# A two-layer decoder on eight cores: the first layer by row tiles, and no products of zeros in the second tile's norm chain

**Trace summary.** How to read it: one execution, slowest core, us unless ns; L and a number is a source line. 1 busy time by engine, 2 the same in 40 slices (tenths; PEclk the granted TensorE clock), 3 DMA queues, 4 the chain that set the end, 5 groups by cost and what they waited for, 6 DMA issues and landing times.

```text
span 170.0 us, 2417 instructions; the slowest of 8 cores (163.1 to 170.0 us)
## 1 busy us (share of the span) xinstructions
PE 154.8 (91%) x774; PEld 117.5 (69%) x777; DVE 122.5 (72%) x292; ACT 92.9 (55%) x260; POOL 80.7 (47%) x74
## 2 busy tenths in 40 slices
PE   6898879999999798899999999999999999999940
PEld 2275759899977346665888888888888888784410
DVE  4098978989546997869679977797696755107693
ACT  3028959758715855045466363667949488811401
POOL 6913994493994003900001947499988360600000
PEclk9999999999999999988888888888888888888885
DMA  6888989920176740000000000000000000000000
GB/s 94 262 208 222 261 298 327 337 78 4 27 124 218 271 104 0 0 0 2 4 0 0 0 0 0 0 4 4 0 0 0 0 0 0 4 0 0 0 2 31
DMA packets 9548, 12.26 MB, mean 72 GB/s; under 512 B 1048, under 2 KB 7872, under 8 KB 9280
## 3 DMA queue, kind: packets, MB, share of 16 engines
q1 hardware_dynamic: 9392, 11.98, 24.7%
q10 hardware_dynamic: 144, 0.13, 0.2%
HBM read 11.95 MB, written 0.16 MB: 71 GB/s over the span
## 4 chain that ended last, share of the span: by engine, by line
PE 62%; DVE 27%; ACT 3%; DMA 3%; issue 2%; SPq 1%; DVEq 0%
PE sc L360 27%; PE work L360 13%; PE ov L360 11%; PE tp L364 7%; DMA first<-in_w_qk 3%; PE tp L360 3%; DVE neg_max L1057 2%; DVE wide L1044 2%; DVE stats L995 1%; DVE wide L1264 1%; DVE qk_rot L1034 1%; DVE rope_b L1372 1%; DVE inner L1257 1%; DVE turn L1027 1%; DVE turn L1022 1%
## 5 line engine op out<-in xcount | busy, mean ns | idle before, releaser
L1610 POOL TENSOR_TENSOR drive<-drive,wide 128x512 f32<-128x512 f32 x8 | 10.2, 1274 | 34.5 <-DVE drive L1123 34.5
L856 ACT ACTIVATE probs<-sc,neg_max 128x256 f32<-128x256 f32 x32 | 14.9, 470 | 19.3 <-DVE neg_max L1394 19.3
L360 PE MATMUL sc<-second,first 128*128 128x256 f32 x64 | 21.9, 455 | 0.6 <-DVE first L1377 0.6
L360 PE MATMUL sc<-w_o,inner 128*128 128x256 f32 x64 | 19.5, 437 | 0.0
L1603 POOL TENSOR_TENSOR drive<-du,wide 128x1024 f32<-128x1024 f32 x8 | 18.8, 2362 | 0.5
L1394 DVE TENSOR_REDUCE neg_max<-sc 128x2 f32<-128x512 f32 x16 | 11.0, 685 | 10.2 <-PE sc L360 10.2
L360 PE MATMUL work<-x3T,w_q 128*128 128x256 f32 x64 | 17.3, 423 | 0.0
L360 PE MATMUL ov<-first,v 128*128 128x256 f32 x56 | 17.1, 436 | 0.0
L360 PEld LDWEIGHTS sc<-second,first 128*128 128x128 f32 x64 | 12.6, 223 | 5.2 <-issue 2.5
L360 PEld LDWEIGHTS work<-x3T,w_q 128*128 128x128 f32 x64 | 13.7, 214 | 2.3
L728 ACT ACTIVATE probs<-probs,inv 128x256 f32<-128x256 f32 x32 | 14.4, 502 | 0.0
(11 more groups left out here) (260 smaller groups left out, 342.2 us busy)
## 6 DMA issues: line engine op xcount, KB each, us to landing
w_q<-in_w_q SPq DMA_DIRECT2D x1, 2048.0 KB, 13.9
w_o<-in_w_o SPq DMA_DIRECT2D x1, 2048.0 KB, 18.7
wide<-rows_scratch SPq DMA_DIRECT2D x4, 512.0 KB, 10.9
wide<-rows_scratch SPq DMA_DIRECT2D x4, 256.0 KB, 11.0
first<-in_w_qk SPq DMA_DIRECT2D x2, 256.0 KB, 4.6
w_f<-in_w_f SPq DMA_DIRECT2D x2, 256.0 KB, 7.3
w_k<-in_w_k SPq DMA_DIRECT2D x1, 512.0 KB, 9.3
w_v<-in_w_v SPq DMA_DIRECT2D x1, 512.0 KB, 13.1
```

What stands on the lines that cost most here:

```text
L360: return pe.matmul(out_, lhsT, rhs, start=first, stop=last)
L856: ins = nc.scalar.activation(probs1[:, h % 3, t, :], bk.ap[:, t * T:(t + 1) * T], ACT.Exp, bias=neg_max1[:, h, t:t + 1], accum_out=sums1[: ...
L1610: g.tensor_tensor(st, st, c_rep[:, k, :, :], ALU.mult).then_inc(pool_step, 1)
```

**Starting point.**

- median of 3 runs: 172.17 us (171.85 to 176.77)
- profiled execution: its own time: 171.82 us
- profiled execution: span of its slowest core (core 4): 170.0 us
- spans of cores 0 and 1, granted clock: 163.1 and 164.4 us, 0.991 and 0.988
- spans of cores 2 to 7, granted clock: 169.4 to 170.0 us, 0.880 to 0.886
- core 4, TensorE / VectorE / ScalarE / GpSimd busy: 154.8 / 122.5 / 92.9 / 80.7 us
- granted clock of core 4 from 66 to 70 us, and from 70 to 74 us: 1.00, 0.81

**Reference program.**

```python
# layer 0
q, k, v = split(x @ Wqkv.T); 16 heads of 16          # rotary on q and k
a = softmax(q @ k.T / 4 + causal_mask) @ v            # mask: key index > query index is -inf
x = layernorm(x + a @ WO.T)
att = softmax((x_ctx @ Wq.T + bq) @ (x_ctx @ Wk.T + bk).T)
x = layernorm(x + x @ att.T)                          # "ctx_out" in the kernel
xn = x / sqrt(mean(x * x) + 1e-8)                     # ternary linear layer ("quant", "ffn")
gamma = mean(abs(weight)); w_t = clip(round(weight / (gamma + 1e-8)), -1, 1)
s = max(abs(xn)) / 127; xq = clip(round(xn / (s + 1e-8)), -127, 127)
x = layernorm(x + (xq @ w_t.T) * gamma * s + bias)
# layer 1: attention with 16 query heads of 128 over 4 key heads, layernorm,
#          a state-space scan over ctx (gated by x), layernorm,
#          a product in float8, layernorm
```

**Change tried.**

- The first layer's attention runs over units. Units 0 to 3 are four heads of row tile 0 each (128 keys); units 4 to 11 are two heads of row tile 1 each (256 keys). Each unit fills one PSUM bank of 512 columns, two banks rotate instead of three, and one reduction takes a unit's maxima.
- Only tile 0 is rotated and split before the first unit; tile 1 follows beneath units 0 and 1. The load of xT comes in two parts.
- Tile 0's norm chain runs beneath units 4 to 11. Tile 1's chain follows the last unit, with tile 0's residual and third norm between its steps.
- The float8 weights move from the first layer's pipeline to steps 10 to 16 of the second layer's. `f8_w`, `conv_in`, `conv` and `tap` share one new buffer.
- Of the products of zeros, the 7 before the first transposes and the two runs of 15 in the norm chain are gone.

```diff
-WARM = {"loads": 8, "rope": 7, "rows": 1, "quant": 15, "ffn": 15, "end": 15, "float8": 10}
+WARM = {"loads": 8, "rope": 7, "rows": 1, "quant": 0, "ffn": 0, "end": 15, "float8": 10}
...
+AT0 = {"energy": 1, "ctx_max": 1, "ctx_exp": 2, "ctx_norm": 3, "scales": 3, "ctx_T": 4, "silu": 5, "weights": 6,
+       "norm": 5, "attn_T": 6, "attn_out": 7, "r1_T": 8, "ctx_out": 9, "quant": 10, "tern": 10, "ssm_x": 10, "xq_T": 11, "ffn": 12, "ssm_dt": 12}
+FLOAT8 = 10
...
+def unit(u):
+
+    return (0, range(4 * u, 4 * u + 4)) if u < QUADS else (1, range(2 * (u - QUADS), 2 * (u - QUADS) + 2))
...
# TensorE
-            ctx_qk()
-            ssm_in()
-
-            pe.wait_ge(s_w["early"], 16)
-            keep_warm("rope")
-            pe.wait_ge(split0, 2 * TT)
-            for p in range(3):
-                qk_transposes(p)
-            for s in range(H + LAG_V):
-                if s < H:
+
+            pe.wait_ge(s_w["early"], 16)
+            for j in range(2):
+                qk_transposes(0, j)
+            ctx_qk()
+            ssm_in()
+            for s in range(STEPS0):
+                if s < UNITS0:
                     scores_a(s)
...
-            rows_first("attn_out", x_in)
-            chain_T("attn_T", attn0, attn0_ready)
-            rows_add("attn_T", attn0T, w_o0)
...
+            rows_first(1)
+            attn_rows_T(1)
+            attn_out_a(1)
+            r1_rows_T(1)
+            keep_warm("rows")
+            rows_add(1, "r1_T", "ctx_out", r1T, xattnT)
+            x3_rows_T(0)
 
             keep_warm("quant")
-            chain_T("xq_T", xq0, xq0_ready)
...
+            xq_rows_T(1)
+            ffn_a(1)
             keep_warm("ffn")
-            chain_T("x3_T", x3, x3_ready)
+            x3_rows_T(1)
...
# VectorE
-            for t in range(TT):
-                rope_0(t)
+            rope_0(0)
+            rope_sum(0)
             low_0(0)
-            low_0(1)
             dve.wait_ge(s_w["late"], 16)
...
-            attn_norm_a()
+            attn_norm_a(1)
             second_tile("attn_T", attn0T)
+            residual_3(0)
             drain(row_bank[1], "attn_out", r1[:, 1, :], row_bank[1].ap[:, 0:D])
             second_tile("r1_T", r1T)
-            stats_1()
-            stats_2()
-            quant_0()
-            with_bias(0)
+            norm_3(0)
+            stats_1(1)
+            stats_2(1)
+            quant_0(1)
+            with_bias(1)
             second_tile("xq_T", xq0T)
-            with_bias(1)
...
+            residual_3(1)
+            norm_3(1)
             second_tile("x3_T", x3T)
...
+                if s == FLOAT8:
+                    float8_scales()
+                if 0 <= s - FLOAT8 < 7:
+                    float8_weights(s - FLOAT8, s - FLOAT8 + 1)
```

More of the change, by code:

```diff
@@ L250, in decoder_kernel @@
         over = sb("over", [P, 3])
-        heads0 = [[f"head{h}" for h in range(H) if h % 3 == r] for r in range(3)]
+        units = [[f"unit{u}" for u in range(UNITS0) if u % 2 == r] for r in range(2)]
         heads1 = [[f"b_head{h}" for h in range(H) if h % 2 == r] for r in range(2)]
-        work = [bank("work0", ["ctx_qk", "energy", "ctx_T", "ssm_x", "ssm_dt", "attn_out", "ctx_out",
-                               "ffn", ("q0", 2)] + [f"q{p}" for p in range(2, PAIRS)] + [f"out{h}" for h in OUT_APART] + ["ffn_c"]),
-                bank("work1", [("attn_1", 0), "q1"])]
@@ L259, in decoder_kernel @@
[L259 to L262, removed]
+        work = [bank("work0", ["ctx_qk", "energy", "ctx_T", "attn_T", "r1_T", "ssm_x", "xq_T", "ssm_dt", "x3_T",
+                               ("q0", 2)] + [f"q{p}" for p in range(2, PAIRS)] + [f"out{h}" for h in OUT_APART] + ["ffn_c"]),
+                bank("work1", ["attn_1", "q1"])]
@@ L263, in decoder_kernel @@
+        sc = [bank("sc0", ["qk0"] + units[0] + ["attn_out", "ctx_out", "ffn"] + heads1[0]),
+              bank("sc1", ["qk1"] + units[1] + heads1[1] + ["end"]),
+              bank("sc2", ["ssm_in"] + [f"qkT1_{j}" for j in range(QUADS)] + ["tern", ("rstd", 2), "k23", ("wo", 0)])]
+        tp = [bank("tp0", [("qkT0_0", 2), "qkT0_2"] + units[0] + ["v1_0"]
                    + [f"b_head{h}" for h in range(0, H, 2)] + [("gate_T", 0)]),
-              bank("tp1", ["qkT1", "qkT4", "qkT7"] + [f"head{h}" for h in range(1, H, 2)] + ["attn_T", "r1_T", "tern_T", "xq_T", "x3_T", "v1_1"]
+              bank("tp1", ["qkT0_1", "qkT0_3"] + units[1] + ["attn_T", "r1_T", "xq_T", "x3_T", "v1_1"]
@@ L265, in decoder_kernel @@
                    + [f"b_head{h}" for h in range(1, H, 2)] + ["xq_T_c"])]
-        ov = bank("ov", ["v", ("attn_0", 0), "gamma", "k0", "k1"] + [f"out{h}" for h in range(H) if h not in OUT_APART])
-        row_bank = [work[0], sc[0]]
+        ov = bank("ov", ["v", "attn_0", "attn_out", "ctx_out", "ffn", "k0", "k1"] + [f"out{h}" for h in range(H) if h not in OUT_APART])
+        row_bank = [ov, sc[0]]
+        rowT_bank = [work[0], tp[1]]
+        attn_bank = [(ov, "attn_0"), (work[1], "attn_1")]
@@ L348, in _ @@
             sp.wait_ge(rows_stored, 32)
-            sp.wait_ge(sc[(H - 1) % 3].full, sc[(H - 1) % 3].filled(f"head{H - 1}"))
+            sp.wait_ge(sc[(UNITS0 - 1) % 2].full, sc[(UNITS0 - 1) % 2].filled(f"unit{UNITS0 - 1}"))
             for g in range(GROUPS):
@@ L415, in ctx_T @@
                 wait_free(work[0], "ctx_T")
-                transposes(work[0].ap, tiles_T(xattn), ident).then_inc(work[0].full, 1)
+                transposes(work[0].ap, blocks_T(xattn), ident).then_inc(work[0].full, 1)
             def ssm_x():
@@ L453, in qk_transposes @@
+                for n in range(KD):
+                    ins = mm(sc[2].ap[:, D + n * P:D + (n + 1) * P], ones[:, :], gdiag[:, n, :], True, True)
+                ins.then_inc(sc[2].full, 1)
+            def qk_transposes(t, j):
+                bk, job = qkT_bank[t][j], f"qkT{t}_{j}"
+                pe.wait_ge(split0, 2 * t + 2)
+                wait_free(bk, job)
                 blocks = [qk_split[:, t, c, 2 * p:2 * p + 2, :, :].rearrange("p h s d -> p (h s d)")
-                          for c in range(2) for t in range(TT)]
+                          for p in (2 * j, 2 * j + 1) for c in range(2)]
@@ L455, in qk_transposes, with scores_a @@
                 transposes(bk.ap, blocks, ident).then_inc(bk.full, 1)
[L457 to L461, removed]
+            def scores_a(u):
+                t, heads = unit(u)
+                bk, width = sc[u % 2], (t + 1) * P
+                j = heads[0] // 4
+                pe.wait_ge(qkT_bank[t][j].free, qkT_bank[t][j].after(f"qkT{t}_{j}"))
+                if u == 0:
@@ L462, in scores_a @@
                     pe.wait_ge(other_rows, 2)
-                if h == 0:
                     pe.wait_ge(s_const, 4)
-                wait_free(bk, f"head{h}")
-                for t in range(TT):
-                    dst = bk.ap[:, t * P:t * P + (t + 1) * P]
+                wait_free(bk, f"unit{u}")
+                for i, h in enumerate(heads):
+                    p, dst = h // 2, bk.ap[:, i * width:(i + 1) * width]
                     mm(dst, qT0[:, p, h % 2, t * P:(t + 1) * P], kT0[:, p, 0:t + 1, :], True, False)
@@ L470, in scores_a, with probs_T_a, values_a @@
                 ins.then_inc(bk.full, 1)
[L472 to L481, removed]
+            def probs_T_a(u):
+                bk = tp[u % 2]
+                pe.wait_ge(sc[u % 2].free, sc[u % 2].after(f"unit{u}"))
+                wait_free(bk, f"unit{u}")
+                transposes(bk.ap, [probs0[:, u % 2, k * P:(k + 1) * P] for k in range(4)], ident).then_inc(bk.full, 1)
+            def values_a(u):
+                t, heads = unit(u)
+                pe.wait_ge(tp[u % 2].free, tp[u % 2].after(f"unit{u}"))
+                if u == 0:
                     pe.wait_ge(ov.free, ov.after("v"))
                     pe.wait_ge(v_ones, 1)
[L484 to L497, removed]
+                bk = attn_bank[t][0]
+                for i, h in enumerate(heads):
+                    n = min(WIDE, H - h)
+                    for k in range(t + 1):
+                        at = (i * (t + 1) + k) * P
+                        ins = mm(bk.ap[:, h * VH0:(h + n) * VH0], probsT0[:, u % 2, at:at + P],
+                                 v0[:, k * H + h:k * H + h + n, :].rearrange("p n d -> p (n d)"), k == 0, k == t)
+                if heads[-1] == H - 1:
+                    ins.then_inc(bk.full, 1)
             def rows_scaled(job):
@@ L519, in chain_T @@
[L519 to L529, removed]
-                                           ident_h[:, :] if src.dtype == BF16 else ident)
-                    ins.then_inc(tp[t].full, 1)
-                    if between and t == 0:
-                        keep_warm(between)
@@ L535, in wait_T, with rows_first, rows_add @@
-            def wait_T(job, t):
-                pe.wait_ge(tp[t].free, tp[t].after(job))
+            def rows_first(t):
+                bk = row_bank[t]
+                pe.wait_ge(s_w["x_in"], 16)
```

(152 more changed lines are left out.)

403 lines of the change are left out of this document (186 added, 217 removed).

**Outcome.** The kernel now needs 5.8% more time.

| | before | after |
|---|---|---|
| median | 174.47 us (171.85 to 177.09, 4 runs) | 182.25 us (181.74 to 184.37, 4 runs) |
| ratio, with 95% interval | | 1.058 (1.054 to 1.062) |
| profiled execution | 171.82 us | 181.74 us |
| span of the slowest core | 170.0 us (core 4) | 179.9 us (core 0) |
| spans of the eight cores | 163.1 to 170.0 us | 175.3 to 179.9 us |

The ratio leaves out executions in which one die was held at a lower clock than the other throughout; the medians contain them, which is why the kernel before stands here at 174.47 us and not at 172.17.

A forecast was written before the change was run, and what follows sets the result against it. Chains of small dependent steps, mostly VectorE's, were taken to bound the slowest core up to the second layer, TensorE behind it. Sum: 172.2 - 0.5 - 2.4 + 0.5 = 169.8 us, range 165.5 to 173.0.

The forecast's parts named there:

- The first scores start about 2.5 us earlier.: Before the first scores, at 17.7 us: three of six splits and one rotated sum with its products come off, about 2.5 us.
- The heads' total on TensorE stays; tile 0's chain takes back 2 us.: Heads' stage: TensorE total stays; fewer maxima and float8 leaving, against tile 0's norm chain entering; 2 us lost.
- The norm chain loses 5 us of paired halves and gains 2.6 us of tile 0's steps.: Norm chain, 46.5 to 65.4 us: halves save about 5 us, tile 0's residual and third norm cost 2.6, net 2.4.
- The granted clock may fall once the zeros are gone: 0.5 us.: Projections and first scores after 65.4 us: a lower clock without products of zeros could cost 2 us, 0.5 counted.
- The stages from 70 us stay, TensorE-bound.: From 70 us on: stages unchanged, fully TensorE-bound on the slow cores.
- The strongest way to a slower time: Larger units on two score banks stretch heads' stage 3 us, half-clock projections add 2 us: 177 us; slower chance 0.11.

**Why the prediction was wrong.**

The prediction gave 169.8 us with a range of 165.5 to 173.0; the kernel took 182.25 us. **The main cause of the measured outcome is the first layer's heads' stage.** From the first scores to the output projection behind the last head it took 30.7 us before and takes 44.4 us on the slowest core now. Of these 13.7 us, 8.1 us are the new order at full clock: with the change in place and products of zeros in TensorE's gaps, all eight cores kept the full clock throughout the stage and it was 38.8 us long on each, as on the one core that kept the full clock without any zeros in the stage. The other 5.6 us are the clock, granted at 0.50 after TensorE had waited. Against that stand 3.1 us from the earlier start.

Step by step:

- **"The first scores start about 2.5 us earlier."** Right: 14.57 us instead of 17.71 on the slowest cores, so 3.1 us, and 2.5 us in the medians of the eight.
- **"The heads' total on TensorE stays; tile 0's chain takes back 2 us."** This is the step that failed. The term was 2 us and measured 8.1 at full clock. Leaving out tile 0's chain altogether took 2.65 us off the stage, so that part was sized about right. What the sum lacked is the rest, 5.5 us that stayed with the chain gone: TensorE stood 5.1 us in gaps instead of 1.6 (that run had 2.65 us of zeros in them, counted as gaps), and did 2.0 us more products than the old stage. Those came in from beside the stage: the ternary weights' sums and transposes (0.7 and 0.4 us) from the norm chain, and, as the first scores now start before tile 1 is split, 24 transposes of split parts instead of 20 (0.5 us) and the end of a context projection (0.4 us). That the gaps come from the coarser units, a bank of 512 columns with four exponentials or a copy before anything can follow, is argued from the waits: 1.1 us on the exponentials of unit 0 and, behind these in ScalarE's queue, 1.1 us on the context attention, then 0.2 to 0.7 us on a unit's copies. No kernel with these units and a third bank was run, so the share of the two banks is not shown.
- **"The norm chain loses 5 us of paired halves and gains 2.6 us of tile 0's steps."** Mis-sized: it went from 17.1 us to 18.1 us, and with zeros in the gaps to 17.4 us on the one core that kept the full clock in it, so some 0.7 us of the growth goes with the clock. Without tile 0's steps it was 15.8 us (up to 16.5 on other cores), so these cost 1.6 us and the halves were worth 1.2 us at most, not 5. VectorE's busy time in the chain fell only from 13.2 to 11.5 us when one tile was left out, and its idle time rose from 3.8 to 4.3 us (0.9 of the 11.5 us is a step that stood beside GpSimd, as below): the dozen steps on one or two numbers a row take 0.16 us whether they hold one tile or two, and the second of two paired full-width steps added 0.3 us only (0.74 us for the pair, 0.41 for one). In addition the softplus work of GpSimd, over at 52.7 us before, now ran until 69.5 us, into this chain: VectorE's first correction of the reciprocal root took 1.12 us there, and 0.22 us in the second tile's copy, where GpSimd was idle:

```profile
66.16 1.12 DVE L1024 SCALAR_TENSOR_TENSOR root<-guess,root 128x1 f32<-128x1 f32 x1
...
76.25 0.22 DVE L1024 SCALAR_TENSOR_TENSOR root<-guess,root 128x1 f32<-128x1 f32 x1
```

  The Trainium skill states in "SBUF — State Buffer", section "SBUF: two separate sides", that GpSimd shares a pair of ports with VectorE under an exclusive lock, so that a VectorE step with two SBUF inputs can block until a GpSimd operation has ended. The trace agrees for GpSimd instructions on two tensors: the long step has two SBUF inputs and ended at 67.28 us, GpSimd's at 67.26, and in the run without tile 0's chain such a step of 1.07 us ended at 60.44 us, GpSimd's at 60.42. Beside GpSimd instructions with one tensor most such steps were not held (0.16 us).
- **"The granted clock may fall once the zeros are gone: 0.5 us."** Right that it fell, wrong in place and sign. The 0.81 that it read as the effect of light work was there with TensorE busy without a gap too (60.0 of 60 us from 90 to 150 us in the kernel before). It fell in the heads' stage, where the change takes no zeros away but lets TensorE wait, at 54 to 55 us on seven of eight cores (on the eighth at 60 us) and on seven already between 18 and 28 us. Zeros in all gaps of the changed kernel brought the opening product from 77.0 back to 72.3 us. Zeros in its norm chain alone brought the ratio from 1.058 to 1.042. In the old order the removed zeros are no cost but a gain: with the same three runs of zeros gone from the kernel before, it took 0.977 (0.972 to 0.981) of its time.
- **"The stages from 70 us stay, TensorE-bound."** Wrong. Before, TensorE was busy 30.0 of 30 us at 0.81 from 110 to 140 us on core 4; after, 25.95 of 30 us at 1.00 on core 0:

```profile
110.00:140.00 30.00, 25.95 (x128) 20.42 (x127) 26.59 (x36) 18.01 (x55) 23.10 (x20) 1.00 0.00 1
```

  The second layer went from 104.6 to 102.9 us. The clock hid a loss here: two cores of the kernel before kept 1.00 and took 97.8 us, and the fastest three of the kernel after, without a fall in this stretch, took 100.8. With the float8 weights computed in the first layer again, four cores of the new order took 98.8 to 98.9 us. So the float8 work that the change moved costs the second layer about 2 us now that VectorE (26.59 of 30 us; 21.41 on core 0 of the kernel before) is the busier engine. The slowest core's 102.9 us contain a later fall of the clock:

```profile
148.00:154.00 6.00, 5.54 (x21) 0.72 0.00 0
```

  The Trainium skill, "TensorE: Matmul & The Clock Gate", section "Seeing it yourself", describes a third state beside 1.2 and 2.4 GHz, a "Peak-current limiter: 13/16 clock (1.95 GHz) once three cores of a die run dense matmuls". The 0.81 of the trace is that ratio. By this rule both kernels would be held in the second layer, and the kernel after would gain nothing there; measured, all eight cores of the kernel before without its zeros in the norm chain stood at 1.00 from 90 to 150 us with TensorE busy 55 of 60 us, and in the kernel before two cores of a die stood at 1.00 while its other two stood at 0.81. So here the measurement decides.
- **The strongest way to a slower time** came nearest: two banks with larger units, and half clock in the projections, at 177 us. It gave the units 3 us; the gaps that stayed without tile 0's chain are 3.5 us more than before, and the work moved into the stage 2.0. It gave the half clock 2 us behind the norm chain; the clock cost 5.6 us in the heads' stage, where no term stood for it.

The sum with measured terms, on the slowest core: 65.4 - 3.1 + 8.1 + 5.6 + 1.0 = 77.0 us for the opening product, and 77.0 + 102.9 = 179.9 us.

**What to carry to other kernels.**

Before work is slipped "beneath" a stage, compare that stage's idle time on the engine it needs: here TensorE had 1.6 us free in 30.7, and neither its products nor the waits of coarser units could be hidden. Halving the rows of a chain of dependent steps does not halve it: steps on a number or two a row cost the same for one tile as for two, and a paired full-width step costs less than two single ones. Price it step by step, or from the chain with one half left out (here 15.8 against 17.1 us). And judge filler products by the whole kernel: they kept the clock up in a chain that VectorE bounds anyway, and the old order was 2.3% faster without them and the 7 ahead of the first transposes.

**What the runs showed of the hardware that was not expected.**

- The clock of the second layer differed with the same real products: in the profiled runs 0.81 on six of eight cores in the kernel before and on all eight with zeros in every gap of the new order, but 1.00 on all eight in the kernel before without its zeros, and on all eight in the kernel after from 90 to 145 us. In the run without tile 0's chain four cores, two of each die, stood at 0.81 and the other four at 0.97 to 1.00. What decides it is open. A fall just before the second layer is not enough to avoid it: with zeros in every gap the slowest core was at 0.54 from 66 to 70 us and at 0.81 from 82 us on.
- Two gaps of 1.1 us within 3 us went ahead of the fall to half clock, and not on every core: of eight cores with the same program, from 18 to 28 us the mean granted clock of the kernel after was 1.00 on one, 0.83 on two and 0.61 to 0.66 on five, with the same two gaps on the core that did not fall. Between the fastest and the slowest core (175.3 and 179.9 us) this fall accounts for up to 2.7 us, the later output projection; another 2.0 us came in the second layer, where the slowest fell again from 148 to 154 us.
- A VectorE step on one or two numbers a row took 0.16 to 0.22 us, and with two tensor inputs 1.07 to 1.12 us when it started beside a GpSimd instruction of 1.3 us on two tensors, with which it ended. Beside a GpSimd instruction on one tensor and a number it mostly took 0.16 us.
